# Preparation spread over 25 steps, a second PSUM copy moved to ScalarE, and output rows scaled as they leave PSUM

**Profiler page.** How to read it: one execution, slowest core, us unless ns; L and a number is a source line. 1 busy time by engine, 2 the same in 40 slices (tenths; PEclk the granted TensorE clock), 3 DMA queues, 4 the chain that set the end, 5 groups by cost and what they waited for, 6 DMA issues and landing times.

```text
span 4171.2 us, 87187 instructions
## 1 busy us (share of the span) xinstructions
PE 3801.6 (91%) x35297; PEld 3165.7 (76%) x35297; DVE 3035.3 (73%) x6293; ACT 2379.4 (57%) x4997; POOL 12.2 (0%) x21
## 2 busy tenths in 40 slices
PE   4899989998899988999889998899998999889997
PEld 2687858887688876887768876687767887679975
DVE  7877758776687766877678776787757877577655
ACT  4555556554665546655465554655546655565545
POOL 1000000000000000000000000000000000000000
PEclk9999989999999999999999999999999999999998
DMA  3333205332043311533114331243312432023211
GB/s 131 126 108 98 73 0 169 110 109 69 16 162 113 109 59 37 167 108 101 44 46 164 108 101 40 75 141 106 99 36 91 139 111 94 24 82 99 89 42 42
DMA packets 314307, 379.41 MB, mean 91 GB/s; under 512 B 20142, under 2 KB 251054, under 8 KB 313614
## 3 DMA queue, kind: packets, MB, share of 16 engines
q1 hardware_dynamic: 313898, 373.76, 27.5%
HBM read 304.81 MB, written 68.88 MB: 90 GB/s over the span
## 4 chain that ended last, share of the span: by engine, by line
PE 74%; DVE 17%; ACT 5%; issue 4%; DMA 0%; SPq 0%; DVEq 0%; POOL 0%; ACTq 0%; POOLq 0%
PE bank L1515 31%; PE bank L1562 15%; PE bank L1664 9%; PE bank L1428 5%; PE bank L1494 3%; PE bank L1486 2%; PE bank L1540 2%; DVE work L818 2%; DVE work L795 2%; PE bank L1530 2%; PE bank L1411 2%; PE bank L1652 2%; ACT work L1198 1%; DVE x L856 1%; DVE work L803 1%
## 5 line engine op out<-in xcount | busy, mean ns | idle before, releaser
L1515 PE MATMUL bank<-work,wt 128*128 128x256 f16 x13824 | 1739.4, 274 | 2.3 <-DVE work L818 2.3
L1515 PEld LDWEIGHTS bank<-work,wt 128*128 128x128 f16 x13824 | 1334.7, 98 | 138.3 <-DVE work L818 4.5
L818 DVE TENSOR_TENSOR work<-bank,work 128x360 f16<-128x360 f32 (+1 forms) x1536 | 847.4, 552 | 341.4 <-ACT work L1188 332.1
L1188 ACT ACTIVATE work<-bank 128x360 f16<-128x360 f32 (+1 forms) x1536 | 746.4, 487 | 469.9 <-PE bank L1562 438.1
L1562 PE MATMUL bank<-work 128*128 128x180 f16 (+1 forms) x9216 | 1008.0, 246 | 1.5 <-DVE work L818 0.6
L1562 PEld LDWEIGHTS bank<-work 128*128 128x128 f16 x9216 | 776.9, 97 | 64.5 <-issue 33.5
L1174 ACT ACTIVATE work<-work 128x512 f16<-128x512 f32 (+1 forms) x640 | 375.0, 586 | 463.5 <-DVE work L795 463.0
L1167 ACT ACTIVATE work<-bank,small 128x512 f32<-128x512 f32 (+1 forms) x640 | 411.0, 642 | 262.7 <-PE bank L1486 250.6
L795 DVE SCALAR_TENSOR_TENSOR work<-work,bank 128x512 f32<-128x512 f32 (+1 forms) x640 | 400.5, 626 | 192.6 <-ACT work L1167 189.8
L803 DVE SCALAR_TENSOR_TENSOR work<-work 128x512 f16<-128x512 f32 (+1 forms) x640 | 406.4, 635 | 77.1 <-ACT work L1174 73.5
L1664 PE MATMUL bank<-wqkvt,work 128*128 128x384 f32 x1024 | 374.3, 522 | 0.0
(11 more groups left out here) (161 smaller groups left out, 3423.6 us busy)
## 6 DMA issues: line engine op xcount, KB each, us to landing
work<-xt_scratch SPq DMA_DIRECT2D x1536, 128.0 KB
x<-in_x_dram SPq DMA_DIRECT2D x64, 512.0 KB, 5.7
xt_scratch<-work SPq DMA_DIRECT2D x128, 256.0 KB, 3.7
out_dram<-x SPq DMA_DIRECT2D x64, 512.0 KB, 3.0
work<-in_x_dram SPq DMA_DIRECT2D x56, 512.0 KB, 5.1
work<-in_x_dram SPq DMA_DIRECT2D x42, 640.0 KB, 4.1
work<-in_x_dram SPq DMA_DIRECT2D x14, 576.0 KB, 5.0
work<-in_L_conv_w_conv_dram SPq DMA_DIRECT2D x1, 2304.0 KB, 13.7
```

The lines of the kernel that those rows point to most:

```text
L818: nc.vector.tensor_tensor(lo, src, hi, ALU.subtract).then_inc(s("s_lo"), 1)
L1188: nc.scalar.activation(hi, src, ACT.Copy).then_inc(s("s_hi"), 1)
L1515: ins = mm(bank[BANK_O[oh]][:, 0:MP].rearrange("p (u n) -> p u n", u=MB), wt[:, k * NH + half, a, oh * P:(oh + 1) * P], S[par][b][:, half, ...
```

**Timings so far.**

| | before |
|---|---|
| time, median of 3 runs | 4166.08 us (4162.39 to 4176.35) |
| profiled execution: time, span | 4173.01 us, 4171.2 us |
| TensorE matmul busy | 3801.6 us (91%) |
| VectorE busy | 3035.3 us (73%) |
| ScalarE busy | 2379.4 us (57%) |
| mean granted TensorE clock | 0.958 |
| chain that ended last | PE 74%, DVE 17%, ACT 5%, issue 4% |

**Computes.**

```python
# layer 0: offsets and masks from a 3x3 conv, bilinear samples, einsum with w_conv
out = conv3x3(gn(x), w_off) + b_off
o1, o2, m = split(out, 3, axis=1)              # dy, dx, mask of 9 taps
y = bilinear(gn(x), ys + o1, xs + o2) * sigmoid(m)
x = x + einsum("bkhw,ok->bohw", y, w_conv)
# layer 1: linear attention with 4 heads of 32, 4 memory entries
q, k, v = split(einsum("oc,bchw->bohw", w_qkv, rms_norm(gn(x), g1)), 3)
context = einsum("bhdn,bhen->bhde", softmax_n(concat(mk, k)), concat(mv, v))
o = einsum("oc,bchw->bohw", w_out, context * softmax_d(q) * scale) + b_out
x = x + rms_norm(o, g2)                        # o / norm over channels * g2 * 16
```

**Patch.** The plan of a chunk gets two more steps (last 24 instead of 22; it starts one step earlier, at 54). Each half tile is normalized in a step of its own, and split in a step of its own, where before both halves were normalized in one step; the three VectorE passes over the offsets are spread over steps of their own. The second PSUM copy of the turned tiles moves from VectorE to ScalarE. In the output, the diagonal matrices go: ScalarE copies the first 128 pixels of a unit out of PSUM with the reciprocal as its scale, VectorE does the other 128, and TensorE then turns the scaled rows by transposes, one unit later than before.

```diff
...
-Plan = namedtuple("Plan", "stats gap at space turn0 turned0 turn1 turned1 offs off_hi off_lo spread_d used_d spread_m used_m last banks")
-INLINE = Plan(17, 4, 55, 16, 5, 6, 7, 8, (10, 11), 12, 13, 15, 16, 18, 19, 22, (6, 6, 6, 6))
-ALONE = Plan(0, 1, 14, 7, 5, 6, 7, 8, (6, 7), 9, 10, 12, 13, 12, 14, 17, (6, 7, 2, 3))
+Plan = namedtuple("Plan", "stats gap at space turn0 turned0 turn1 turned1 offs off_hi off_lo spread_d used_d read_d spread_m used_m last banks")
+INLINE = Plan(18, 4, 54, 16, 6, 7, 8, 9, (11, 12), 13, 14, 16, 17, (18, 19, 20), 19, 20, 24, (6, 6, 6, 6))
+ALONE = Plan(0, 1, 14, 7, 6, 7, 8, 9, (7, 8), 10, 11, 13, 14, (15, 15, 16), 13, 15, 18, (6, 7, 2, 3))
...
     ekx = [carve(26912 + 512 * n, 512, f32) for n in range(2)]
-    odiag = [carve(26912 + UP * n, UP, f32) for n in range(2)]
     ow = [carve(21792 + 512 * n, 512, f32) for n in range(3)]
...
-    OPENED2 = ["hx_read", "a_full", "conv_done", "conv_half", "off_ready", "o_sqrt", "o_copied"]
+    OPENED2 = ["hx_read", "a_full", "o_scaled", "conv_done", "conv_half", "off_ready", "o_sqrt", "o_copied"]
     OPENED_NS = ["s_lo"]
...
                     for c in range(NC):
-                        if g == max(0, 2 * c + 3 - AHEAD):
+                        if g == max(0, 2 * c + 4 - AHEAD):
                             output(i - 1, i - 1, c)
...
-        def normalize(n, c):
+        def normalize(n, c, h):
...
             a, b = max(0, c * RC - 1), min(H, (c + 1) * RC + 1)
-            for h in range(NH):
-                v = xs[c % 2][:, h, inside(c)]
-                nc.vector.tensor_scalar(v, x[:, h, a * W:b * W] if first else v, gst[0][:, 9, h:h + 1], gst[0][:, 10, h:h + 1], ALU.mult,
-                                        ALU.add).then_inc(s("xn_ready"), 1)
+            v = xs[c % 2][:, h, inside(c)]
+            nc.vector.tensor_scalar(v, x[:, h, a * W:b * W] if first else v, gst[0][:, 9, h:h + 1], gst[0][:, 10, h:h + 1], ALU.mult,
+                                    ALU.add).then_inc(s("xn_ready"), 1)
...
             nc.vector.tensor_tensor(lo, xs[c % 2][:, h, inside(c)], hi, ALU.subtract).then_inc(s("xn_lo"), 1)
-
-        def transposed(n, c, plan):
-
-            dve.wait_ge(s("xt_ready1"), n * NC + c + 1)
-            dve.wait_ge(s("xt_out1"), (n * NC + c) * 16 + OPEN)
-            nc.vector.tensor_copy(stage[1], bank[plan.banks[0]][:, :].bitcast(f16)).then_inc(s("xt_copied1"), 1)
...
                 nc.vector.tensor_scalar(r_d[64:105, :], r_d[64:105, :], -8.0, SX, ALU.max, ALU.mult).then_inc(s("r_read"), 1)
-            if k == plan.used_d + 1:
+            if k == plan.read_d[0]:
                 rd.at((n * NC + c) * R_STEPS + 1)
...
                                                apply_absolute_value=True))
+            if k == plan.read_d[1]:
+                rd.at((n * NC + c) * R_STEPS + 2)
+                dve.wait_ge(s("r_read"), n * NC + c + 1 + OPEN)
                 rd.inc(nc.vector.tensor_copy(dxw[64:64 + KK, cols], r_d[64:64 + KK, :]))
-            if k == plan.used_d + 2:
+            if k == plan.read_d[2]:
                 rd.at((n * NC + c) * R_STEPS + 3)
...
             for c, k in chunk_steps(plan, g):
-                if k == 0:
-                    normalize(n, c)
-                if k in (2, 3):
-                    low_part(n, c, k - 2)
-                if k == plan.turned1:
-                    transposed(n, c, plan)
+                if k in (0, 1):
+                    normalize(n, c, k)
+                if k in (3, 4):
+                    low_part(n, c, k - 3)
                 if k == plan.off_lo and isinstance(n, int):
...
                 ocn.wait()
-                if n >= 2:
-                    dve.wait_ge(s("o_turned"), at - 1)
-                for t in range(2):
-                    ins = nc.vector.tensor_scalar(odiag[n % 2][:, t * P:(t + 1) * P], ident32[:, :],
-                                                  c1[:, 5, cs.start + t:cs.start + t + 1], None, ALU.mult)
-                ins.then_inc(s("odiag_ready"), 1)
-            if n >= 1:
-                m, at = n - 1, i * NU + n - 1
+                if n >= 3:
+                    dve.wait_ge(s("o_turned"), at - 2)
+                nc.vector.tensor_scalar(ow[n % 3][:, C:2 * C], bank[BANK_U[n % 2]][:, C:2 * C], c1[:, 5, cs.start + 1:cs.start + 2],
+                                        None, ALU.mult).then_inc(s("o_scaled"), 1)
+            if n >= 2:
+                m, at = n - 2, i * NU + n - 2
                 dve.wait_ge(s("o_turned"), at + 1)
...
                 sampled_low(i * (NM * NJ) + g, par, j)
-                if i > 0 and AHEAD + g <= NU:
+                if i > 0 and AHEAD + g <= NU + 1:
                     output_step(i - 1, AHEAD + g)
...
-        def high_part(n, c):
+        def high_part(n, c, h):
...
             v = slice(W if c == 0 else 0, XW - W if c == NC - 1 else XW)
-            for h in range(NH):
-                act.wait_ge(s("xn_ready"), (n * NC + c) * NH + h + 1)
-                nc.scalar.activation(xp[c % 2][:, 0, h, v], xs[c % 2][:, h, v], ACT.Copy).then_inc(s("xn_hi"), 1)
+            act.wait_ge(s("xn_ready"), (n * NC + c) * NH + h + 1)
+            nc.scalar.activation(xp[c % 2][:, 0, h, v], xs[c % 2][:, h, v], ACT.Copy).then_inc(s("xn_hi"), 1)
...
                 at = n * NC + c
-                if k == 1:
-                    high_part(n, c)
-                if k == plan.turned0:
-                    act.wait_ge(s("xt_ready0"), at + 1)
-                    act.wait_ge(s("xt_out0"), at * 16 + OPEN)
-                    nc.scalar.activation(stage[0], bank[plan.banks[0]][:, :].bitcast(f16), ACT.Copy).then_inc(s("xt_copied0"), 1)
+                if k in (1, 2):
+                    high_part(n, c, k - 1)
+                for t in range(2):
+                    if k == (plan.turned0, plan.turned1)[t]:
+                        act.wait_ge(s(f"xt_ready{t}"), at + 1)
+                        act.wait_ge(s(f"xt_out{t}"), at * 16 + OPEN)
+                        nc.scalar.activation(stage[t], bank[plan.banks[0]][:, :].bitcast(f16),
+                                             ACT.Copy).then_inc(s(f"xt_copied{t}"), 1)
                 if k == plan.off_hi:
...
-            at = i * NU + n
-            cs = slice(2 * (n % 8), 2 * (n % 8) + 2)
-            act.wait_ge(s("o_psum"), at + 1)
-            act.wait_ge(s("o_sqrt"), at - 2 + 1 + 2)
-            for t in range(2):
-                ins = nc.scalar.activation(sq[n % 2][:, t, 0:C], bank[BANK_U[n % 2]][:, t * C:(t + 1) * C], ACT.Square,
-                                           accum_out=c1[:, 6, cs.start + t:cs.start + t + 1])
-            ins.then_inc(s("o_squared"), 1)
-            act.wait_ge(s("o_squared"), at + 1)
-            nc.scalar.activation(c1[:, 3, cs], c1[:, 6, cs], ACT.Sqrt, scale=1.0 / C).then_inc(s("o_sqrt"), 1)
-            if n >= 3:
-                act.wait_ge(s("o_turned"), at - 2)
-            nc.scalar.activation(ow[n % 3], bank[BANK_U[n % 2]][:, :], ACT.Copy).then_inc(s("o_copied"), 1)
+            if n >= 1:
+                m, at = n - 1, i * NU + n - 1
+                at5 = 2 * (m % 8)
+                act.wait_ge(s("o_scaled"), at + 1 + 2)
+                if m >= 3:
+                    act.wait_ge(s("o_turned"), at - 2)
+                nc.scalar.activation(ow[m % 3][:, 0:C], bank[BANK_U[m % 2]][:, 0:C], ACT.Copy,
+                                     scale=c1[:, 5, at5:at5 + 1]).then_inc(s("o_copied"), 1)
+            if n < NU:
+                at = i * NU + n
+                cs = slice(2 * (n % 8), 2 * (n % 8) + 2)
+                act.wait_ge(s("o_psum"), at + 1)
+                act.wait_ge(s("o_sqrt"), at - 2 + 1 + 2)
+                for t in range(2):
+                    ins = nc.scalar.activation(sq[n % 2][:, t, 0:C], bank[BANK_U[n % 2]][:, t * C:(t + 1) * C], ACT.Square,
+                                               accum_out=c1[:, 6, cs.start + t:cs.start + t + 1])
+                ins.then_inc(s("o_squared"), 1)
+                act.wait_ge(s("o_squared"), at + 1)
+                nc.scalar.activation(c1[:, 3, cs], c1[:, 6, cs], ACT.Sqrt, scale=1.0 / C).then_inc(s("o_sqrt"), 1)
...
                 sampled_high(i * (NM * NJ) + g, par, j)
-                if i > 0 and AHEAD + g < NU:
+                if i > 0 and AHEAD + g <= NU:
                     output_unit(i - 1, AHEAD + g)
...
                 pe.wait_ge(s("o_copied"), at - 2 + 1 + 2)
+                pe.wait_ge(s("o_scaled"), at - 2 + 1 + 2)
                 for t in range(2):
...
                 ins.then_inc(s("o_psum"), 1)
-            if n >= 1:
-                m, at = n - 1, i * NU + n - 1
+            if n >= 2:
+                m, at = n - 2, i * NU + n - 2
                 pe.wait_ge(s("o_copied"), at + 1 + 2)
-                pe.wait_ge(s("odiag_ready"), at + 1)
+                pe.wait_ge(s("o_scaled"), at + 1 + 2)
                 pe.wait_ge(s("y_ready"), at + OPEN)
...
                     for t in range(2):
```

(12 more changed lines are left out.)

**Effect.** Run time went down by 1.5%.

The changed kernel takes 4108.63 us (median of 4 runs, 4103.9 to 4112.6), the kernel before on the same chip 4169.69 us: a ratio of 0.9845, 95% interval 0.983 to 0.986, or 61 us less. The profiled execution spans 4105.7 us, 65.5 us less than the one before.

What follows compares the result with a forecast made beforehand. The prediction took TensorE to bound the kernel at both changed places; 30 to 45 us from the output and 35 to 45 us from the preparation made about 77 us off 4166, so 4089 us, range 4038 to 4140.

Steps and rivals of the forecast that it cites:

- 30 to 45 us from the output: Output: saving expected from replacing the turning matmuls by fp32 transposes, 30 to 45 us of about 64 us less TensorE work.
- 35 to 45 us from the preparation: Preparation: saving expected from spreading normalize passes and taking 43.6 us of copies off VectorE, 35 to 45 us.
- The sum of 77 us: Whole kernel: output and preparation savings together, about 77 us off 4166, giving 4089 us.
- one more step: First image's preparation and last output: one additional step in each costs 3 us or so.
- TensorE bounds both places: Output and preparation: TensorE bounds the kernel at both, busy for 91% of the span, with 74% of the chain.
- 64 us of work off TensorE: Output: transposes instead of turning matmuls leave TensorE about 0.5 us less a unit, 64 us in all.
- nearly full beside it: Output: 41.2 us of waits for the sum into x show VectorE nearly full, so not all TensorE time returns.
- crowded VectorE steps hold the coefficients up: Preparation: two 1.13 us normalize passes in one VectorE step make coefficients late; TensorE idles 64.6 us in 56 waits.
- over half of the 64.6 us of waits: Preparation: share of TensorE's waits for coefficients that spreading passes and moving copies off VectorE should save.
- the slower matmuls behind them: Preparation: slower matmuls after TensorE's waits, counted with the saved waits in the 35 to 45 us.
- The rival: Output: ScalarE's scaled copy waits for VectorE, 0.5 us a unit, 64 us; preparation gains 20; 4210 us; chance slower 0.07.

**Why the sum came out right and one term of it wrong.**

The forecast was 4089 us in a range of 4038 to 4140; measured were 4108.63 us. It expected 30 to 45 us from the output and 35 to 45 us from the preparation. The output gave 5.8 us and the preparation 54.9 us, as read between the same instructions in the two traces. That the total came so near is in part luck: one term was some 30 us too large and the other some 15 us too small. (The sum of 77 us also leaves out the 3 us that the forecast itself charges for one more step; the middle of its terms less these is 74.5.)

The main cause of the gain is that TensorE no longer stands as long for the sampling coefficients of the next macro, which VectorE delivered late from a backlog of passes: 64.6 us of this wait before, 30.3 us after. Macros with a preparation beside them fell from 371.8 to 363.9 us an image, while those of the last image, which has none, stayed at 307.9. About half of the 54.9 us goes with the wait itself. The other half, 26 us by an estimate from the traces, is TensorE's clock: before the change 16 of 21 such waits of 2.0 to 2.2 us were followed by a stretch of lower granted clock, each drop cost about 1.65 us, and in the changed kernel, with waits of 1.1 to 1.3 us in their place, the clock read 1.00 after every one.

- That TensorE bounds both places was right for the preparation. For the output it was the wrong step. The forecast took 64 us of work off TensorE and let half of it come back; 62.4 us of busy time did go (147.1 to 84.7 us), but the waits for the sum into x rose from 41.2 to 73.0 us, and those for ScalarE's copy from 15.2 to 23.1 us. The forecast took VectorE for nearly full beside it, as a discount: VectorE was busy for 32.4 of the 37.4 us in the first macro before the change.
- Inside the macro two steps fell from 5.90 to 5.40 us, as forecast. The forecast left out that this is given back at the ends: from the last coefficients to the first convolution matmul the first image now takes 4.4 us instead of 2.9, with one more step of the pipeline there, and in that image the steps ahead of the macro didn't become shorter (12.50 and 12.71 us).
- Why not more: the turning waited for a sum that stood in VectorE's order behind the reciprocal and scaling of a newer unit, and so behind ScalarE's root. With the sum into x put ahead of the scaling, the same instructions took 4090.84 us (0.9805 of before, 0.9788 to 0.9821), two steps 5.23 us and VectorE 96% busy. The output beside the next macros then took 26.7 us less than before the change instead of 5.5, close to the low end of the forecast. So order first, and then VectorE's own work, held the output.
- That crowded VectorE steps hold the coefficients up was right, and the term too small: 54.9 us. It expected over half of the 64.6 us of waits, and 34.3 us of them went; too small was what it allowed for the slower matmuls behind them. Which edit does it was half wrong. The copy moved to ScalarE alone gave nothing (4175.13 us, 1.0001 of before, 0.9991 to 1.0011), so the 43.6 us of VectorE time in that sum were worth nothing: the wait for the coefficients stayed at 65.3 us. The spreading and the earlier start without the copy gave 4116.96 us (0.9866). And the start of the chunks at step 54 instead of 55, which the forecast passed over, alone gave 4119.69 us (0.9878, 0.9861 to 0.9894).
- Start and spreading aren't two gains. Both act on the same place, a macro's last steps and the first of the next, where TensorE waited 2.00 us before the change, 1.12 us after it and 0.60 us with the earlier start alone. The changed kernel with its start put back to 55 took 4089.97 us (0.9796), so the earlier start, a gain by itself, costs a little beside the spreading. About 9 us of its lead over the change lie in the macros with preparation; 6 us lie in output code that is the same, where the granted clock read higher inside the macros, and why it did was not tested.
- The rival, in which ScalarE's scaled copy waits for VectorE and lengthens each unit by 0.5 us, did not come: the output beside the next macros became 5.5 us shorter, not longer. Of TensorE's 22.0 us of waits for that copy at the output unit 19.5 us lie ahead of the macros, where the turning had waited for ScalarE's copy before. The one more step, priced at 3 us, doesn't show at the first image's preparation (first convolution matmul at 154.2 us before, 154.1 after, but 153.9 to 159.3 in the other kernels' traces, so 3 us can't be told there) or in the last output (51.2 and 50.9 us).

"Perfetto Trace Analysis" of the Trainium skill, in the section "Engine Utilization", halves TensorE's peak for the form of matmul that it calls FP32_LOW_HIGH. The trace agrees in so far as each fp32 matmul of the turning stood as two records (1024 for 512) and four took 1.13 us, while four fp32 transposes stand as four records and take 0.63 us; that these matmuls are of that form it doesn't show.

Left open: the output half alone was not run, nor the spreading at step 55 with the old output; their shares are read from stretches of the traces. Whether the clock ahead of the macro fell because of less matmul work or of its kind was not separated either.

**What to carry to other kernels.**

In a static schedule of in-order engines, what counts is the backlog of the helper engine just ahead of the result that the bounding engine waits for, not its total: 43.6 us of passes moved away elsewhere gave nothing, a start of the preparation one step earlier, with nothing removed, 53 us. So find the wait, follow the helper's run without a gap back from it, compare when the run begins with when the bounding engine is ready, and try shifting the whole plan by a step before rewriting it. Look at the clock behind a wait too: here it was worth about as much as the wait. Work taken off the bounding engine in a loop of three engines returns only as far as the next one lets it: check in what order the helper reaches the operation that releases it (here worth 17 us). The end of that loop, where a deeper pipeline runs out, belongs in the sum.

**What the runs showed of the hardware.**

ScalarE needed 1.02 us to copy 128x1024 f16 out of PSUM where VectorE needed 0.68 us; with the copy moved alone the kernel took 4175.13 us, 1.0001 of before, so hidden it cost nothing. After one of the 2.0 us waits of TensorE in the kernel before, the granted clock of the next microseconds read 1.00, and after another 0.77 and then 0.50 with ten convolution matmuls at 1.80 us instead of 1.25: the same gap cost more in one image than in another, and 16 of the 21 waits of 2.0 to 2.2 us were followed by such a drop (1.00 is the upper level, 2.4 GHz, 0.50 the lower, 1.2 GHz; a value between is a stretch that holds both). In the output steps ahead of the macros, where TensorE got less work, its granted clock fell from 0.73 to 0.64 in the first image; over the seven images it read 0.73 to 0.86 before and 0.64 to 0.80 after. "TensorE: Matmul & The Clock Gate" of the Trainium skill says in its Part 1 that the default state is throttled and that activity releases the throttle; these rows agree.
